# Set-up folded into the first edge stage, its zeros rearranged, and its scatters eight groups behind their gathers

**Profiler page.** The page is one execution under the profiler, slowest core; times in us unless marked ns, Lnnn a source line. Parts: engine busy times, 40 slices in busy tenths (PEclk is TensorE's granted clock), DMA queues, the critical chain, the costliest instruction groups (busy, mean ns, idle before and its releaser), DMA issues. The chain is left out here.

```text
span 5174.8 us, 64182 instructions
## 1 busy us (share of the span) xinstructions
PE 3093.7 (60%) x13916; PEld 2112.7 (41%) x13916; DVE 2452.7 (47%) x8681; ACT 2583.1 (50%) x6425; POOL 2914.5 (56%) x2552
## 2 busy tenths in 40 slices
PE   1222222455455445499999688888789999832222
PEld 1111111211333333255555465555557777622222
DVE  3444444699222222178888233333268888711111
ACT  3555555566332233288888343333379999700000
POOL 4777777211777777612222677777711111277777
PEclk9555555799677776699999799989889999955555
DMA  7333334577333333355555333333334444333333
GB/s 279 87 86 87 87 88 104 152 235 222 68 62 59 60 59 61 44 188 204 204 204 189 73 68 66 66 66 67 52 121 143 141 144 140 120 63 59 60 60 48
DMA packets 382548, 567.13 MB, mean 110 GB/s; under 512 B 88418, under 2 KB 192039, under 8 KB 380828
## 3 DMA queue, kind: packets, MB, share of 16 engines
q0 software_dynamic: 180320, 219.93, 21.7%
q1 hardware_dynamic: 194950, 312.71, 18.8%
q10 hardware_dynamic: 7222, 33.88, 1.7%
HBM read 307.63 MB, written 258.63 MB: 109 GB/s over the span
## 5 line engine op out<-in xcount | busy, mean ns | idle before, releaser
L264 POOL DMA_INDIRECT agg<-msg_out,msg_target x392 | 629.0, 1605 | 162.2 <-issue 116.2
L240 PE MATMUL att_sums<-att_val,att_same 128*128 128x130 f32 x784 | 183.5, 427 | 752.6 <-ACT att_val L434 399.2
L240 PEld LDWEIGHTS att_sums<-att_val,att_same 128*128 128x128 f32 x784 | 171.1, 330 | 764.8 <-issue 764.8
L240 PE MATMUL conv_sums<-conv_x_dst,conv_same 128*128 128x128 f32 x784 | 181.2, 424 | 455.7 <-DMA conv_x_dst<-xw,conv_idx 216.8
L876 PE MATMUL msg_p_src<-ident,msg_u 128*128 128x128 f32 x392 | 146.1, 386 | 510.7 <-ACT msg_u L812 510.5
L969 POOL TENSOR_TENSOR gru_inv<-gru_var,power 128x4 f32<-128x4 f32 x98 | 146.7, 1497 | 506.5 <-DVE gru_var L1006 506.5
L1200 POOL DMA_DIRECT2D out_rows<-ff_res x98 | 53.0, 541 | 633.1 <-ACT ff_xw L1364 631.4
L264 POOL DMA_INDIRECT out_rows<-conv_out,conv_target x196 | 315.5, 1610 | 85.0 <-issue 66.8
L240 PEld LDWEIGHTS conv_sums<-conv_x_dst,conv_same 128*128 128x128 f32 x784 | 168.6, 327 | 468.2 <-issue 299.9
L264 POOL DMA_INDIRECT agg<-att_out,att_target x196 | 316.3, 1614 | 76.6 <-issue 57.3
L876 PEld LDWEIGHTS msg_p_src<-ident,msg_u 128*128 128x128 f32 x392 | 75.6, 193 | 530.7 <-ACT msg_u L812 530.4
(11 more groups left out here) (177 smaller groups left out, 10243.7 us busy)
## 6 DMA issues: line engine op xcount, KB each, us to landing
x<-natt_x POOLq DMA_DIRECT2D x98, 262.0 KB, 2.8
gru_x<-x SPq DMA_DIRECT2D x98, 262.0 KB, 2.7
natt_agg<-agg SPq DMA_DIRECT2D x98, 260.0 KB, 3.1
agg<-zero SPq DMA_DIRECT2D x49, 512.0 KB
natt_x<-in_x SPq DMA_DIRECT2D x98, 256.0 KB, 2.9
msg_row<-in_dst_row SPq DMA_DIRECT2D x98, 256.0 KB, 3.3
gru_agg<-agg SPq DMA_DIRECT2D x98, 256.0 KB, 3.2
xb<-gru_xb SPq DMA_DIRECT2D x98, 256.0 KB, 3.3
```

The source lines that it names most:

```text
L240: product = nc.tensor.matmul(sums[:, j, 0:columns], K.same[:, s, i, (j - first) * P:(j - first + 1) * P], rows[:, s, i, :], start=(i == fi ...
L264: pool.indirect_dma_start(table[:, :], bass.IndirectOffsetOnAxis(ap=K.target[:, s, j:j + 1], axis=0), out[:, s, j, :], None, compute_op=AL ...
```

**Starting point.**

- time, median of 3 runs: 5178.82 us (5177.74 to 5179.68)
- the profiled execution's own time: 5176.47 us, span 5174.8 us
- scatters of the first edge stage, L264: 196, mean 1614 ns on GpSimd
- gathers of it from sources, L284: 196, mean 1009 ns on GpSimd
- GpSimd busy, 400 to 600 us: 159.49 of 200 us
- ScalarE, VectorE busy, 400 to 600 us: 115.01 and 83.26 of 200 us
- DMA share, 25 to 50 / 50 to 75 / 400 to 600 us: 1.02 / 1.01 / 0.39
- first DMA of zeros issued by ScalarE's queue: at 8.24 us

**Reference program.**

```python
h = jnp.maximum(_layernorm(x, axis=-1), 0.0)
row, col = (edge_index[0], edge_index[1])      # and a loop at every node
norm = jnp.linalg.norm(x, axis=1)              # x here is h
alpha = jnp.sum(x[row] * x[col], axis=1) / (norm[row] * norm[col])
alpha = alpha * beta[0]
amax = jax.ops.segment_max(alpha, row, num_segments=num_nodes)
alpha = jnp.exp(alpha - amax[row])
denom = jax.ops.segment_sum(alpha, row, num_segments=num_nodes)
alpha = alpha / denom[row]
out = jax.ops.segment_sum(alpha[:, None] * x[col], row, num_segments=num_nodes)
...
x = x + _L0_gnn_ref(h, L0_gnn_beta, edge_index)
...
```

**Modification.** The separate set-up stage goes, and its memsets, loads and small operations move into the first edge stage. The buffer of zeros shrinks from 4096 to 1024 columns, and the DMAs that write zeros read it again and again, in runs of 1024 values (4 KB) where they were 4096 (16 KB). SyncE's zeros start eight groups later and the last eight come after the loop. GpSimd's scatters run eight groups behind the gathers in place of four, with six `out` buffers in place of two; `target` keeps two, and VectorE stages it six groups behind in place of two. The loops of GpSimd and ScalarE go by six groups in place of two.

```diff
+WAIT_CLEARS = 8
+ZERO_RUN = 1024
+LATE = 8
...
-def sweep(eng, groups, step, ring=2, lead=1):
-
-
-    head = -(-HEAD // ring)
+def sweep(eng, groups, step, ring=2, lead=1, first=HEAD):
+
+
+    head = -(-first // ring)
...
+def runs(part):
+
+
+    if part.shape[1] <= ZERO_RUN:
+        return part
+    return part.rearrange("p (n f) -> p n f", f=ZERO_RUN)
+
+
+def zeros_of(c, columns):
+
+    if columns <= ZERO_RUN:
+        return c["zero"][:, 0:columns]
+    return c["zero"][:, :].unsqueeze(1).to_broadcast([P, columns // ZERO_RUN, ZERO_RUN])
...
-def setup(nc, c, loads, beta_col):
-
-    sc = Scope(nc, "setup")
-    loaded = sc.sem("loaded")
-    shift_ready = sc.sem("shift_ready")
-    lead_ready = sc.sem("lead_ready")
-    w_ready = sc.sem("w_ready")
-    with nc.Block(no_gpsimd_drain=True) as block:
-        @block.scalar
-        def _(act):
-            for dst, src in loads:
-                act.dma_start(dst, src).then_inc(loaded, 16)
-            act.wait_ge(loaded, 16 * len(loads))
-            act.wait_ge(lead_ready, 1)
-
-            nc.scalar.activation(c["w_self"][:, :], c["lead"][:, :], ACT.Exp).then_inc(w_ready, 1)
-            act.wait_ge(w_ready, 1)
-            nc.scalar.activation(c["w_ident"][:, :], c["ident"][:, :], ACT.Copy, scale=c["w_self"][:, :])
-
-        @block.vector
-        def _(dve):
-            nc.vector.memset(c["zero"][:, :], 0.0)
-            nc.vector.memset(c["ln_eps"][:, :], LN_EPS)
-            nc.vector.memset(c["one"][:, :], 1.0)
-            nc.vector.memset(c["power"][:, :], -0.5)
-            dve.wait_ge(loaded, 16 * len(loads))
-
-            nc.vector.tensor_scalar_max(c["shift"][:, :], beta_col[:, :], 0.0).then_inc(shift_ready, 1)
-            dve.wait_ge(shift_ready, 1)
-            nc.vector.tensor_tensor(c["lead"][:, :], beta_col[:, :], c["shift"][:, :],
-                                    ALU.subtract).then_inc(lead_ready, 1)
-    sc.close()
...
-def add_rows(pool, K, table, out, out_ready, added, g, s, j):
+def add_rows(pool, K, table, out, out_ready, added, g, s, j, o=None):
...
-                            out[:, s, j, :], None, compute_op=ALU.add).then_inc(added, 16)
+                            out[:, s if o is None else o, j, :], None, compute_op=ALU.add).then_inc(added, 16)
...
+def edge_pool_late(pool, K, groups, gathers, free, table, out, out_ready, added, lag, table_clear):
+
+
+    def step(g, k, s):
+        e, uses = s % 2, RING // 2 * k + s // 2
+        if isinstance(g, int) and g == lag:
+            pool.wait_ge(*table_clear)
+        pool.wait_ge(K.idx_in[e], 16 * (uses + 1))
+        if past(g, 2):
+            free(g)
+            pool.sem_inc(K.ticks, 1)
+        for first in range(0, T, SET):
+            if past(g, lag):
+                for j in range(first, first + SET):
+                    add_rows(pool, K, table, out, out_ready, added, g - lag, (s - lag) % 2, j, (s - lag) % RING)
+            for j in range(first, first + SET):
+                for source, rows, at, landed in gathers:
+                    pool.indirect_dma_start(
+                        rows[:, e, j, :], None, source[:, :],
+                        bass.IndirectOffsetOnAxis(ap=K.idx[:, e, at + j:at + j + 1], axis=0)
+                    ).then_inc(landed[e], 16)
+
+    sweep(pool, groups, step, RING, 1, 2 * RING)
+    for g in range(groups - lag, groups):
+        for j in range(T):
+            add_rows(pool, K, table, out, out_ready, added, g, g % 2, j, g % RING)
+    pool.wait_ge(added, 16 * T * groups)
...
-    out = sc.sb("out", [P, 2, T, A0])
+    out = sc.sb("out", [P, RING, T, A0])
...
+            def clear_next(g):
+                sp.dma_start(block_of(clears, g), zeros_of(c, clears.shape[2])).then_inc(cleared, 16)
+
             def step(g, k, s):
                 if past(g, 2):
                     sp.wait_ge(src_in[s], 16 * T * k)
@@ -341,8 +359,11 @@
                     sp.wait_ge(K.saved, g - 1)
                     sp.sem_inc(sc.ticks, 1)
                 index_loads(sp, K, g, k, s, idx_d, row_d)
-                sp.dma_start(block_of(clears, g), c["zero"][:, 0:clears.shape[2]]).then_inc(cleared, 16)
-            sweep(sp, groups, step)
+                if past(g, WAIT_CLEARS):
+                    clear_next(g - WAIT_CLEARS)
+            sweep(sp, groups, step, 2, 1, WAIT_CLEARS)
+            for g in range(groups - WAIT_CLEARS, groups):
+                clear_next(g)
...
-            edge_pool(pool, K, groups, [(x, x_src, 0, src_in), (x, x_dst, T, dst_in)], free, table, out,
-                      out_ready, added, 4, (own_cleared, 16 * len(own_clears)))
+            edge_pool_late(pool, K, groups, [(x, x_src, 0, src_in), (x, x_dst, T, dst_in)], free, table, out,
+                           out_ready, added, LATE, (own_cleared, 16 * len(own_clears)))
...
+            nc.vector.memset(c["zero"][:, :], 0.0).then_inc(zero_ready, 1)
+            nc.vector.memset(c["ln_eps"][:, :], LN_EPS)
+            nc.vector.memset(c["one"][:, :], 1.0)
+            nc.vector.memset(c["power"][:, :], -0.5).then_inc(consts_ready, 1)
             for s in range(2):
                 last = nc.vector.memset(val[:, s, :, D + 1:D + 2], 1.0)
             last.then_inc(ones_ready, 1)
+            dve.wait_ge(first_in, 16 * len(loads))
+            nc.vector.tensor_scalar_max(c["shift"][:, :], c["beta"][:, :], 0.0).then_inc(shift_ready, 1)
+            dve.wait_ge(shift_ready, 1)
+            nc.vector.tensor_tensor(c["lead"][:, :], c["beta"][:, :], c["shift"][:, :],
+                                    ALU.subtract).then_inc(lead_ready, 1)
...
-                if past(g, 2):
-                    stage_targets(nc, dve, K, g - 2, s, targets_all, added, True)
-            sweep(dve, groups, step)
+                if past(g, LATE - 2):
+                    stage_targets(nc, dve, K, g - (LATE - 2), s, targets_all, added, True)
+            sweep(dve, groups, step, 2, 1, LATE)
             back(groups - 1, (groups - 1) % 2)
             scores(groups - 1, (groups - 1) % 2)
-            for g in (groups - 2, groups - 1):
+            for g in range(groups - (LATE - 2), groups):
...
         @block.scalar
         def _(act):
+            for dst, src in loads:
+                act.dma_start(dst, src).then_inc(first_in, 16)
+            act.wait_ge(zero_ready, 1)
+            act.sem_inc(sc.ticks, 1)
             for part, zeros in own_clears:
                 act.dma_start(part, zeros).then_inc(own_cleared, 16)
             act.wait_ge(ones_ready, 1)
+            act.wait_ge(consts_ready, 1)
+            act.wait_ge(lead_ready, 1)
+            nc.scalar.activation(c["w_self"][:, :], c["lead"][:, :], ACT.Exp).then_inc(w_ready, 1)
+            act.wait_ge(w_ready, 1)
+            nc.scalar.activation(c["w_ident"][:, :], c["ident"][:, :], ACT.Copy, scale=c["w_self"][:, :])
...
-            def sums_out(g, s):
+            def sums_out(g, s, o):
                 act.wait_ge(summed, g + 1)
-                if past(g, 2):
-                    act.wait_ge(added, 16 * T * (g - 1))
-                nc.scalar.activation(out[:, s, :, :], sums[s][:, :, 0:A0], ACT.Copy).then_inc(out_ready, 1)
-
-            def step(g, k, s):
+                if past(g, RING):
+                    act.wait_ge(added, 16 * T * (g - RING + 1))
+                nc.scalar.activation(out[:, o, :, :], sums[s][:, :, 0:A0], ACT.Copy).then_inc(out_ready, 1)
+
+            def step(g, turn, o):
+                s = o % 2
...
-                    sums_out(g - 2, s)
+                    sums_out(g - 2, s, (o - 2) % RING)
...
-            sweep(act, groups, step)
...
+            sweep(act, groups, step, RING, 1, 2 * RING)
...
-        c["zero"] = sb("zero", [P, ZEROS * clear_rows * D // P])
+        c["zero"] = sb("zero", [P, ZERO_RUN])
...
-            piece = P * c["zero"].shape[1]
+            piece = P * ZEROS * ZERO_RUN
             for at in range(0, flat.shape[0], piece):
                 size = min(piece, flat.shape[0] - at)
-                yield flat[at:at + size].rearrange("(p f) -> p f", p=P), c["zero"][:, 0:size // P]
+                while size % (P * ZERO_RUN) and size > P * ZERO_RUN:
+                    size -= size % (P * ZERO_RUN)
+                rest = min(piece, flat.shape[0] - at) - size
+                yield runs(flat[at:at + size].rearrange("(p f) -> p f", p=P)), zeros_of(c, size // P)
+                if rest:
+                    yield (flat[at + size:at + size + rest].rearrange("(p f) -> p f", p=P), c["zero"][:, 0:rest // P])
...
-        setup(nc, c, loads[:first], c["beta"])
-        edges_attention(nc, c, a["x"], a["idx"], a["src_row"], agg0, EG, targets_src, own_clears, clears[0],
+        edges_attention(nc, c, a["x"], a["idx"], a["src_row"], agg0, EG, targets_src, loads[:first], own_clears, clears[0],
```

(14 more changed lines are left out.)

**Effect.** The kernel needs nearly the same time, 0.46% more.

The changed kernel takes 5203.92 us (median of 5 runs, 5202.84 to 5205.69) against 5178.84 for the kernel before: 25.1 us more, ratio 1.0046 with a 95% interval of 1.0035 to 1.0057. It is slower, as forecast, by more than the forecast 15 us and inside the range.

A forecast was written before the change was run, and what follows sets the result against it. GpSimd was taken to bound the first edge stage: third group at 67, six groups in 67 us, first scatter near 134, then 742.9 us mixed and 96.8 emptying, ending near 974, 15 us later: 5194 us, range 5178 to 5210.

The forecast's parts named there:

- the forecast 15 us: First edge stage: ends near 974, 15 us later than before, giving 5194 us; slower by over 0.2% had chance 0.69.
- The break-even: First edge stage: 839.7 us after the first scatter, before 863.7, so it gains only if eight groups are gathered by 118.8.
- the forecast's counter-case: Start: zeros do not block ScalarE's queue, third group near 35, first scatter 102, 5162 us; faster by over 0.2%: 0.14.
- The term that was too small: Start of first edge stage: third group's gathers, behind ScalarE's zeros and first result, begin at 60 to 75, likely 67.
- the pace of the six groups gathered freely: After the third group starts: two groups take 22.4 us, six 67, so the first scatter comes near 134.
- 1.6 us for an earlier third group: Start of first edge stage: third group's gathers likely at 67, where they began at 68.61 before.

**Why the prediction was right, and which term was too small.**

**The main cause is the lag, and it was read rightly.** The forecast said that the mixed steps stay at 18.1 us, since GpSimd issues gathers and scatters with hardly a gap, and that four groups more of lag trade four mixed steps (gathers and scatters in turn) for four groups gathered alone at the start and four scattered alone at the end, in the emptying. With the lag alone put back from eight groups to four, the kernel took 5182.45 us in place of 5203.92, and its first edge stage ended 21.1 us sooner. That is most of the 25.1 us by which the change is slower. The price of one group of lag is 11.37 us of gathering alone (six groups in 68.2 us in the changed kernel) plus 12.06 of emptying (96.46 us for eight groups) less one mixed step of 18.11, so 5.3 us, and four groups make about 21.

**Why a group alone is dear.** In a mixed step the wait of one pair of scatters for the pair before is filled by gathers, and the wait of gathers for a free row buffer and its indices is filled by scatters: from 400 to 600 us the changed kernel's GpSimd worked 159.47 us in 134 instructions, and the usual 0.30 us ahead of each is all the rest. Alone, neither is filled: in the emptying of the changed kernel GpSimd idles before every pair (timeline):

```profile
940.16 1.55 POOL L248 DMA_INDIRECT agg<-att_out,att_target  x1 [2.52 <-DMA agg<-att_out,att_target]
942.02 1.55 POOL L248 DMA_INDIRECT agg<-att_out,att_target  x1 [0.30 <-issue]
946.23 1.55 POOL L248 DMA_INDIRECT agg<-att_out,att_target  x1 [2.65 <-DVE att_target L235]
948.08 1.55 POOL L248 DMA_INDIRECT agg<-att_out,att_target  x1 [0.30 <-issue]
952.17 1.55 POOL L248 DMA_INDIRECT agg<-att_out,att_target  x1 [2.53 <-DMA agg<-att_out,att_target]
```

A pair takes 6.0 us (946.23 - 940.16, 952.17 - 946.23), of which 2.5 to 2.7 are idle ahead of its first scatter. The wait for VectorE's target in it is the same wait one step on: by the code, VectorE stages the next target when the scatters of two groups earlier have landed. Most of the price is this wait: over the usual 0.30 us it comes to about 2.3 us a pair, 4.6 a group, where the six groups gathered alone waited some 1.2 us each. The two together are a little more than the 5.3, as single gathers and scatters are somewhat shorter alone.

**The break-even was the right question.** The forecast said that the change gains only if eight groups are gathered by 118.8 us, and that two row buffers, and ScalarE computing only behind the zeros that its queue issues, would not let it. The first scatter came at 143.43. Even with runs of 16 KB, when ScalarE was free at 44.93 in place of 64.71, it came at 133.42. So the forecast's counter-case, a queue that takes the zeros without blocking and a first scatter at 102, did not come about.

**The term that was too small is ScalarE's blocked time at the start.** The forecast put the third group of gathers, which needs ScalarE's result of the first, at 67 (60 to 75), a little before the 68.61 of the kernel before, and gave no sum for it. It was 75.23, just past that range, and that is 8.2 of the 9.4 us by which the first scatter came later than forecast; the pace of the six groups gathered freely, 68.2 us where 67 had been forecast, gave the other 1.2. The forecast named the shorter runs of zeros but gave them no price of their own. With the runs alone put back from 4 to 16 KB, ScalarE started at 44.93 in place of 64.71, the third group at 63.48, and the kernel took 5191.55 us, 12.4 less. The short runs did not delay the zeros themselves: with them the zeros started 2.4 us sooner and were through before 74 us, without them before 76. They delayed the engine that issues them. In both cases its queue came free with some 1300 packets left, which were 3.43 MB in short runs and 11.28 MB in long ones.

The Trainium skill, in DMA: Bandwidth & Descriptors, section "Issuing engines are not separate DMA queues", calls the time to initiate a DMA "usually small relative to the DMA itself". In runs of 4 KB it was not: fourteen DMAs of zeros took 57.72 us in ScalarE's queue, of some 71 us until all zeros had moved. In runs of 16 KB thirteen took 18.14 us, and the three small ones behind them another 21.3, where they took 3.9 behind the short runs.

**What the change gave back.** With lag and runs both put back, the folded set-up, the late zeros of SyncE and the rest took 5171.37 us, 7.4 under the kernel before. The third group then started at 63.41, 5.2 us before the 68.61 of the kernel before, and the fourth no longer waited for its indices as it had there (timeline of the kernel before), so that the first scatter came 8.6 us sooner (86.22 against 94.82):

```profile
84.69 0.94 POOL L284 DMA_INDIRECT att_x_src<-in_x,att_idx  x1 [6.40 <-DMA att_idx<-in_idx]
```

From the kernel before to the changed one it is thus 7.4 us less for these, 20.2 more for the lag (5191.55 - 5171.37, both with long runs) and 12.4 more for the short runs, which make the whole by their construction. That the parts hardly touch each other is seen in the other order: the lag costs 21.5 us with short runs, and the runs 11.1 at a lag of four (5182.45 - 5171.37). The forecast had 1.6 us for an earlier third group in place of both the gain and the price of the runs. That the two have opposite signs was luck: without the 7.4 us given back the kernel would have taken some 5211 us, just past the range to 5210. That the change loses by its lag was not luck.

**What to carry to other kernels.**

Where one engine is full in the mixed steps of a pipeline, as GpSimd was here, more lag between its two kinds of work has nothing to gain there and costs at both ends: price each step of lag as work alone at the start plus work alone at the end, less one mixed step. Ask first what a longer lag would hide; here the zeros were through before 74 us, and at a lag of four the first scatter came at 96.85. When the pieces of bulk DMAs are made shorter, look at when the engine that issues them first computes and not only at when the data lands. To issue them from an engine with nothing to do in the meantime would follow from this, but was not tried here.

**What the runs showed of the hardware.**

The same 26 MB of zeros held the issuing queue of ScalarE until 64.6 us (from 2.97) in runs of 4 KB and until 44.8 us (from 5.37) in runs of 16 KB, although the zeros moved until 73 to 74 us and 75 to 76 us. When the queue came free, 1354 packets (3.43 MB) and 1256 packets (11.28 MB) were left to move: close in number, far apart in bytes. A small index load asked for while the DMA engines were full came 11.3 us later at its user (52.19 to 63.48), and 3.3 us later when they were about to be free (71.96 to 75.23). It did not wait for the zeros queued before it on the other queue to end. An indirect DMA of 128 rows kept GpSimd for about 1.0 us as a gather and 1.6 us as a scatter with an add, with 0.30 us ahead of each.
